# A two-layer conditioned transformer on one core: banks for four of the up chunks, and the order of exponentials and gelus

## The chip, the core and the metric

One core of a Trainium2 chip runs the whole program. The metric is the device time of one execution in microseconds (us). Engines are TensorE (PE, with its weight loads as PEld), VectorE (DVE), ScalarE (ACT), GpSimd (POOL) and SyncE (SP), which only issues DMAs here. They run side by side and wait for each other through semaphores.

## What is computed

64 sequences of 64 tokens with 256 features go through two transformer layers, with 16 heads of 16 features and an MLP of 1024 hidden features. In short, for each layer:

```
xn = layernorm(x);  xm = xn * mul(cond) + add(cond)
x  = x + gate_a * (attention(xm) @ Wproj + bproj)      # layer 1 has no gates; causal in layer 0, padding mask in layer 1
xn = layernorm(x);  xm = xn * mul'(cond) + add'(cond)
x  = x + gate_m * (gelu(xm @ W1 + b1) @ W2 + b2)
```

The products with Wqkv, W1 and W2 are made of three products of a rounded high part and a rest each ("hi" and "lo": hi x hi, hi x lo, lo x hi), which is why xm, the weights and the hidden values exist twice.

## The kernel before, in words

Tokens are worked on in batches of 512 (8 sequences), 8 batches per layer, 16 batch passes in all. `schedule` runs 17 steps. Step n does the attention of pass n and the MLP of pass n - 1 (m in the code) at the same time, so step 0 has attention alone, and step 16 the MLP alone. Steps 1 to 7 have attention and MLP of layer 0, step 8 attention of layer 1 and MLP of layer 0, steps 9 to 15 both of layer 1. Every engine has its own hand-written order of work in a function `step`; nothing reorders it afterwards.

PSUM has eight banks, named in pairs: `bank_s` (scores, and the attention's normed input), `bank_t` (transposed probabilities), `bank_o` (attention output in columns 0 to 271, its transpose from column 384, the projection in columns 0 to 255 of `bank_o[0]`, and values of two token tiles in `bank_o[1]`), `bank_l` (the MLP).

**TensorE** in a step: q, k, the transposes of the MLP's input, v (all through `split_products`, L351); `scores(0)`; `up_first_two` (L465, L470), which makes chunks 0 and 1 of the MLP's hidden layer; `up` for chunks 2 and 3 (L351). A chunk is 128 hidden features by 512 tokens and six matmuls. In a loop over g = 1 to 3 the attention of sequences 2g-2 and 2g-1 (`probs_transposes` L421, `pv` L437, `attn_transpose` L442, `project` L448) alternates with scores of the next pair of sequences (L403, L408), with the up chunks 4 to 7 one at a time (g = 1) and with `down` (L483), whose tile of 128 tokens has 24 matmuls, three for each chunk. The last pair of sequences and `down` tile 3 end the step, with the transposes of the next pass's normed input (`transposes_a`, L337) among them. Chunk c is written to `bank_l[c % 2]`, so `up(c)` waits until ScalarE has read chunk c - 2:

```
wait(pe, gelu_done, MC * m + c - 1)
split_products(bank_l[c % 2][:, :], ...)
```

**ScalarE** in a step: q, k (L908, L914), values (L922), the high part of the MLP's input (L967); `load_gelu` (L942), a tiny activation that brings the gelu table in early; gelu (L947) and the high parts `hidden_hi` (L959) of chunks 0 to 3; exponentials 0 and 1 (`exps`, L926), transposed probabilities read 0 and 1 (L931), exponentials 2 and 3, gelus 4 to 7 with their high parts, and for the rest of the step reads of `probsT` (L931) and `attnT` (L937) and exponentials. Gelu and exponential are in different tables; a change of function between them brings an ACT_TABLE_LOAD. `hid_full` holds four chunks, so `gelu(c)` also waits for GpSimd's `hidden_rest(c - 4)`.

**VectorE**: keys (L701, L703), the MLP's modulation (L644, L650), values 0 and 1 (L713), `rest` (L664), values 2 and 3 (L713), then `shift` for each sequence: a maximum over keys (L724) and the difference from it (L727), ahead of the exponential. Later come `divide` (L733, L737), the additions `add_projection` (L743, L750) and `add_down` (L756, L762), statistics (L616 to L627) and `normalise` (L633) for the next pass. `down` tile 2 and `pv` of the later pairs wait for these additions to have emptied the bank.

**GpSimd**: in a step `residual` "a" of tiles 0 and 1 (L1090, L1092), `hidden_rest` of chunks 0 to 3 (L1110), residual "a" of tiles 2 and 3, residual "m" of tile 0, `hidden_rest` 4 to 7, residual "m" of tiles 1 to 3, and `rstd` (L1073). `down` tile 0 waits chunk by chunk for `hidden_rest`.

Layer 1's weights replace those of layer 0 on the way: in step 7 Wqkv, in step 8 W1, in step 9 W2, each rounded by ScalarE (L973, L978) with the rest made by GpSimd (L1098, L1103).

Of the kernel before, what the change touches and what calls it, by code (L numbers as in the profile page):

```python
# [81 lines left out]
def build(nc, a, out):  # L82
    with ExitStack() as ctx:
# [131 lines left out]

        def down_read(m, tiles):
            return (down_gated if m < NB else mlp_out, NT * m + tiles)
# [103 lines left out]
        def _(pe):  # L321
# [102 lines left out]
            def pv(n, s):  # L424
# [26 lines left out]
            def up(m, l, c):  # L451
                wait(pe, gelu_done, MC * m + c - 1)
                split_products(bank_l[c % 2][:, :], lambda k, w, x: w1[w][:, k, c * P:(c + 1) * P], lambda k, w, x: xm[x][:, k, :]).then_inc(up_done, 1)
# [76 lines left out]
            def step(st):  # L530
# [27 lines left out]
                for g in range(1, BS // 2):  # L558
                    if g == 1:
                        scores(n, l, b, 1)  # L560
                        if st.mlp:
                            up(m, lm, 4)
                    for s in (2 * g - 2, 2 * g - 1):
                        probs_transposes(n, s)
                    if st.mlp and g == 1:
                        up(m, lm, 5)
                    elif st.mlp:
                        down(m, lm, 0 if g == 2 else 2, 0, MC if g == 2 else 4)
                    for s in (2 * g - 2, 2 * g - 1):
                        pv(n, s)  # L570
                    if g < 3:
                        scores(n, l, b, g + 1)
                    if st.mlp and g == 1:
                        up(m, lm, 6)
                    elif st.mlp and g == 2:
                        down(m, lm, 1, 0, 4)
                    elif st.mlp:
                        down(m, lm, 2, 4, 6)
                    for s in (2 * g - 2, 2 * g - 1):
                        attn_transpose(n, s)  # L580
                    if st.mlp and g == 1:
                        up(m, lm, 7)
                    elif st.mlp and g == 2:
                        down(m, lm, 1, 4, MC)
                    elif st.mlp:
                        down(m, lm, 2, 6, MC)
                    project(n, l, g - 1)
# [23 lines left out]
        def _(dve):  # L611
# [214 lines left out]
            def step(st):  # L826
# [25 lines left out]
                shift(n, 1)  # L852
                if n == 0:
                    tables_l1_and_fold()
# [47 lines left out]
        def _(act):  # L902
# [41 lines left out]
            def gelu(m, l, c):  # L944
                wait(act, up_done, MC * m + c + 1)
                wait(act, hid_lo_done, MC * m + c - 3)
                act.activation(hid_full[:, c % 4, :], bank_l[c % 2][:, :], ACT.Gelu, bias=col(f"b1_{l}", c)).then_inc(gelu_done, 1)  # L947
# [46 lines left out]
            def step(st):  # L994
# [19 lines left out]
                if st.mlp:  # L1014
                    load_gelu()
                    gelu(m, lm, 0)
                    gelu(m, lm, 1)
                    hidden_hi(m, 0)
                    hidden_hi(m, 1)
                    gelu(m, lm, 2)  # L1020
                    hidden_hi(m, 2)
                    gelu(m, lm, 3)
# [6 lines left out]
                if st.mlp:  # L1029
                    hidden_hi(m, 3)  # L1030
                if n == NB - 1:
                    act.wait_ge(v_done, NT * NB)
                    weights_hi(stage_wqkv[1], wqkv, wqkv_loaded[1], wqkv_hi[1])
# [3 lines left out]
                for g in range(1, BS // 2):  # L1037
# [4 lines left out]
                    if st.mlp and g == 1:  # L1042
                        gelu(m, lm, 4)
                        gelu(m, lm, 5)
                        hidden_hi(m, 4)
                        hidden_hi(m, 5)
                        gelu(m, lm, 6)
                    read_attnT(n, 2 * g - 2)
                    read_attnT(n, 2 * g - 1)
                    if st.mlp and g == 1:  # L1050
                        hidden_hi(m, 6)
                        gelu(m, lm, 7)
                        hidden_hi(m, 7)
                    if n == NB and g == 1:
                        act.wait_ge(up_done, MC * NB)
                        weights_hi(stage_w1[1], w1, w1_loaded[1], w1_hi[1])
# [11 lines left out]
        def _(pool):  # L1068
# [59 lines left out]
            def step(st):  # L1128
# [16 lines left out]
                if st.mlp:  # L1145
                    for c in range(4):
                        hidden_rest(m, c)
                residual(n, l, b, "a", (2, 3))
                if n == NB + 1:
                    w2_rest(1)  # L1150
                if st.mlp:
                    residual(*st.mlp, "m", (0,))
                    for c in range(4, MC):
                        hidden_rest(m, c)
                    residual(*st.mlp, "m", (1, 2, 3))
# [68 lines left out]
```

## Time and profile before

| what | value |
|---|---|
| median of 3 runs | 882.59 us (882.17 to 884.65) |
| profiled execution, its own time | 882.15 us |
| its span, first to last instruction | 880.4 us |
| TensorE matmul busy | 851.1 us, 97% |
| VectorE, ScalarE, GpSimd busy | 615.1, 551.8, 373.8 us |
| mean granted TensorE clock | 0.994 |

Between the span and the execution's own time lie 1.75 us, and the execution lies 0.44 us under the median. In rows of the timeline the columns are start (us from the span's start), duration, engine, line, operation, tiles with shapes and count, and in brackets the idle time of the engine before it and who ended it. In busy time by stage the columns are the stretch, its length, busy time (and instruction count) of PE, PEld, DVE, ACT and POOL, the granted clock as a share of full speed, the DMA share and GB/s. A row with a count covers several instructions that overlap a little, so the duration is from the first's start to the last's end.

### The profile page before, as it was taken

The numbers are of one execution on the slowest core, as the hardware profiler recorded it, in microseconds if no ns is written. First come the engines' busy times: TensorE is split into PE (matmuls) and PEld (weight loads), VectorE is DVE, ScalarE is ACT, GpSimd is POOL, SyncE is SP. The second block draws the span as 40 slices with busy tenths as digits, with TensorE's granted clock in tenths as the row PEclk, the third lists the DMA queues.
The fourth block names the chain that finished last, engine by engine and source line by source line (L and its number), as shares of the span: only waits on it lengthen the run. The fifth ranks groups of instructions, "written<-read, shape, count | busy, mean of one in ns | idle before, by whom it ended". The sixth has DMA issues, their size and how long they took to land.

```text
span 880.4 us, 19921 instructions
## 1 busy us (share of the span) xinstructions
PE 851.1 (97%) x7572; PEld 738.3 (84%) x7572; DVE 615.1 (70%) x1606; ACT 551.8 (63%) x1025; POOL 373.8 (42%) x404
## 2 busy tenths in 40 slices
PE   7989999999999999999999999999999999999988
PEld 6767988979898897978878788897988879798877
DVE  6866786868778687776958668577675857767550
ACT  4538467493856749376593856848476584847733
POOL 4605537182452817348073451615235061433424
PEclk9989999999999999999999999999999999999999
DMA  9410040300303021031200301010010101000000
GB/s 312 107 36 14 2 133 1 94 4 1 97 2 97 2 61 37 2 96 40 85 1 1 99 2 51 2 52 2 1 52 2 52 1 27 26 1 25 1 25 25
DMA packets 32974, 36.86 MB, mean 42 GB/s; under 512 B 2224, under 2 KB 30640, under 8 KB 32880
## 3 DMA queue, kind: packets, MB, share of 16 engines
q1 hardware_dynamic: 32880, 35.60, 13.9%
q8 instruction: 60, 0.98, 0.5%
q14 instruction: 34, 0.28, 0.1%
HBM read 27.08 MB, written 8.52 MB: 40 GB/s over the span
## 4 chain that ended last, share of the span: by engine, by line
PE 79%; ACT 13%; issue 5%; DVE 3%; DMA 0%; POOL 0%; POOLq 0%; SPq 0%; DVEq 0%; ACTq 0%
PE bank_l L483 20%; PE bank_l L351 11%; PE bank_t L351 8%; PE bank_o L448 6%; PE bank_o L437 6%; PE bank_s L351 5%; PE bank_t L421 5%; ACT probs L926 4%; ACT hid_full L947 4%; PE bank_s L408 3%; PE bank_l L465 3%; PE bank_o L351 3%; ACT L947 2%; PE bank_o L442 2%; PE bank_l L337 2%
## 5 line engine op out<-in xcount | busy, mean ns | idle before, releaser
L1110 POOL TENSOR_TENSOR hid_lo<-hid_full,hid_hi 128x512 fp32r<-128x512 f32 x128 | 162.9, 1299 | 55.5 <-ACT hid_hi L959 55.1
L483 PE MATMUL bank_l<-w_hi,hid_hi 128*128 128x256 f32 x480 | 146.5, 305 | 0.0
L483 PE MATMUL bank_l<-w_hi,hid_lo 128*128 128x256 f32 x480 | 134.0, 279 | 0.0
L483 PE MATMUL bank_l<-w_lo,hid_hi 128*128 128x256 f32 x480 | 133.8, 279 | 0.0
L724 DVE TENSOR_REDUCE row_max<-bank_s 128x8 f32<-128x512 f32 x128 | 87.8, 686 | 52.9 <-PE bank_s L408 52.4
L931 ACT ACTIVATE probsT<-bank_t 128x512 f32<-128x512 f32 x128 | 69.1, 591 | 67.0 <-PE bank_t L421 67.0
L1073 POOL TENSOR_TENSOR rstd_m<-ve_m,half_neg 128x3 f32<-128x3 f32 (+1 forms) x32 | 23.3, 727 | 182.4 <-DVE ve_m L627 182.4
L483 PEld LDWEIGHTS bank_l<-w_hi,hid_hi 128*128 128x128 f32 x480 | 91.0, 189 | 3.1
L351 PE MATMUL bank_l<-xm_hi,w_hi 128*128 128x512 f32 x192 | 83.1, 433 | 9.1 <-ACT hid_full L947 9.1
L727 DVE TENSOR_TENSOR probs<-bank_s,row_max 128x512 f32<-128x512 f32 x128 | 88.5, 691 | 4.4
L483 PEld LDWEIGHTS bank_l<-w_lo,hid_hi 128*128 128x128 f32 x480 | 90.5, 188 | 0.0
L947 ACT ACTIVATE hid_full<-bank_l,cols 128x512 f32<-128x512 f32 x128 | 84.7, 686 | 9.1 <-PE bank_l L470 2.2
L483 PEld LDWEIGHTS bank_l<-w_hi,hid_lo 128*128 128x128 f32 x480 | 90.1, 188 | 0.0
L937 ACT ACTIVATE attnT<-bank_o 128x128 f32<-128x128 f32 x128 | 30.1, 275 | 92.6 <-PE bank_o L442 92.2
L733 DVE RECIPROCAL recip<-bank_o 128x8 f32<-128x8 f32 x128 | 26.2, 205 | 88.3 <-PE bank_o L437 88.3
L437 PEld LDWEIGHTS bank_o<-vals,probsT 128*64 128x64 f32 x2048 | 64.9, 138 | 16.9 <-issue 5.8
L959 ACT ACTIVATE hid_hi<-hid_full 128x512 fp32r<-128x512 f32 x128 | 77.3, 630 | 1.2
L926 ACT ACTIVATE probs<-probs 128x512 f32<-128x512 f32 x128 | 73.8, 626 | 4.9 <-DVE probs L727 4.6
L437 PE MATMUL bank_o<-vals,probsT 128*64 128x34 f32 x2048 | 72.1, 225 | 4.5 <-ACT probsT L931 4.5
L351 PE MATMUL bank_l<-xm_hi,w_lo 128*128 128x512 f32 x192 | 76.0, 396 | 0.0
L408 PEld LDWEIGHTS bank_s<-kpar,qsel 64*128 64x128 f32 x1024 | 67.8, 189 | 1.6
L448 PE MATMUL bank_o<-wproj,attnT 128*128 128x256 f32 x256 | 67.0, 384 | 1.7 <-ACT attnT L937 1.7
(146 smaller groups left out, 1997.3 us busy)
## 6 DMA issues: line engine op xcount, KB each, us to landing
x_in<-in_x SPq DMA_DIRECT2D x8, 512.0 KB, 6.5
gate_a<-gate_table SPq DMA_DIRECT2D x16, 256.0 KB, 4.3
gate_m<-gate_table SPq DMA_DIRECT2D x16, 256.0 KB, 5.1
between_layers<-x_attn SPq DMA_DIRECT2D x8, 512.0 KB, 5.8
x_in<-between_layers SPq DMA_DIRECT2D x8, 512.0 KB, 4.9
out<-x_attn SPq DMA_DIRECT2D x7, 512.0 KB, 3.3
stage<-in_w SPq DMA_DIRECT2D x2, 1024.0 KB, 10.7
early<-in_wada SPq DMA_DIRECT2D x1, 1024.0 KB, 8.1
```

The source lines that it names most:

```text
L351: mm = pe.matmul(out_, lhs(k, w, x), rhs(k, w, x), start=(i == 0), stop=(i == len(passes) - 1))
L408: mm = pe.matmul(bank_s[u][:, at:at + P].rearrange("p (e k) -> p e k", e=2), qsel[r, j, s, :, :].rearrange("p a q -> p (a q)"), kpar[r, j, ...
L437: mm = pe.matmul(bank_o[s % 2][a * S:(a + 1) * S, pp * VW:(pp + 1) * VW], probsT[:, pp % 2, (s % 2 * KT + pp // 2) * P + a * S:(s % 2 * KT ...
L448: mm = pe.matmul(bank_o[0][:, 0:D], attnT[:, k, t * P:(t + 1) * P], wproj[l][:, k, :], start=(k == 0), stop=(k == KT - 1))
L483: mm = pe.matmul(bank[:, 0:D], hid[x][:, c, t * P:(t + 1) * P], w2[w][:, c, :], start=(c == x == w == 0), stop=(c == MC - 1 and x == 1))
L724: dve.tensor_reduce(row_max[:, x % 2, :], src, AX.X, ALU.max).then_inc(max_done, 1)
L727: dve.tensor_tensor(at, src, row_max[:, x % 2, :].unsqueeze(2).to_broadcast([P, H // 2, S]), ALU.subtract).then_inc(shifted, 1)
L926: act.activation(probs[:, s % 4, :], probs[:, s % 4, :], ACT.Exp, scale=SCALE).then_inc(probs_ready, 1)
L931: act.activation(probsT[:, s % 2, :], bank_t[s % 2][:, :], ACT.Copy).then_inc(probsT_ready, 1)
L947: act.activation(hid_full[:, c % 4, :], bank_l[c % 2][:, :], ACT.Gelu, bias=col(f"b1_{l}", c)).then_inc(gelu_done, 1)
L959: act.activation(hid[0][:, c, :], hid_full[:, c % 4, :], ACT.Copy).then_inc(hid_hi_done, 1)
L1110: pool.tensor_tensor(hid[1][:, c, :], hid_full[:, c % 4, :], hid[0][:, c, :].bitcast(F32), ALU.subtract).then_inc(hid_lo_done, 1)
```

## The change

Chunks 2 and 3 of the MLP's hidden layer get the two banks `bank_o`, so that chunks 0 to 3 have a bank each; the waits of `up`, `down` and `pv` are rewritten for it. On TensorE the up chunks 4 and 5, and 6 and 7, run as pairs, after the transposes and after `attn_transpose`, and `down` tile 0 comes in one piece in front of the second pair's transposes. On ScalarE exponentials 0 and 1 come before all gelus and exponentials 2 and 3 after all of them, and `load_gelu` is gone (its function stays and is still used in step 16). On VectorE `shift` 0 and 1 come before values 2 and 3. On GpSimd `hidden_rest` of all eight chunks runs in one row. The rounding of layer 1's Wqkv (step 7) and W1 (step 8) moves on ScalarE to after the `attnT` reads of the second pair; that of W2 (step 9) stays behind exponentials 0 and 1, which now are in front of the gelus. The core of the diff:

```diff
+        def up_bank(c):
+            return bank_o[c - 2] if c in (2, 3) else bank_l[c % 2]
...
             def pv(n, s):
+                if s < 2 and n > 0:
+                    wait(pe, gelu_done, MC * (n - 1) + 3 + s)
...
             def up(m, l, c):
-                wait(pe, gelu_done, MC * m + c - 1)
-                split_products(bank_l[c % 2][:, :], ...
+                if c == 2:
+                    wait(pe, *proj_read(m, NT))
+                elif c == 3 and m < 2 * NB - 1:
+                    wait(pe, v_act, 8 * (m + 1) + 4)
+                    wait(pe, v_dve, 8 * (m + 1) + 4)
+                elif c == 3:
+                    wait(pe, attnT_ready, BS * (m + 1))
+                else:
+                    wait(pe, gelu_done, MC * m + {4: 1, 5: 2, 6: 5, 7: 6}[c])
+                split_products(up_bank(c)[:, :], ...
...
             def down(m, l, t, first=0, end=MC, alone=False):
+                elif first == 0 and not alone:
+                    wait(pe, gelu_done, MC * m + 7 + t)
...
# TensorE's step, behind up 2 and 3
+                scores(n, l, b, 1)
+                both(probs_transposes, 0)
+                    up(m, lm, 4)
+                    up(m, lm, 5)
+                both(pv, 0)
+                scores(n, l, b, 2)
+                both(attn_transpose, 0)
+                    up(m, lm, 6)
+                    up(m, lm, 7)
+                project(n, l, 0)
+                    down(m, lm, 0)
+                both(probs_transposes, 1)
+                    down(m, lm, 1, 0, 4)
+                both(pv, 1)
+                scores(n, l, b, 3)
+                both(attn_transpose, 1)
+                    down(m, lm, 1, 4, MC)
+                project(n, l, 1)
...
# VectorE's step
-                for t in range(NT):
-                    if st.mlp and t == 2:
-                        rest(m, hi_done_m, lo_done_m)
-                    values(n, t)
+                values(n, 0)
+                values(n, 1)
+                if st.mlp:
+                    rest(m, hi_done_m, lo_done_m)
...
                 shift(n, 0)
                 shift(n, 1)
+                values(n, 2)
+                values(n, 3)
...
# ScalarE's step, with an MLP, behind values 3
+                exps(n, 0)
+                exps(n, 1)
+                    gelu(m, lm, 0)
+                    gelu(m, lm, 1)
+                    hidden_hi(m, 0)
+                    hidden_hi(m, 1)
+                    gelu(m, lm, 2)
+                read_probsT(n, 0)
+                read_probsT(n, 1)
+                    gelu(m, lm, 3)
+                    for c in (4, 5):
+                        hidden_hi(m, c - 2)
+                        gelu(m, lm, c)
+                    hidden_hi(m, 4)
+                read_attnT(n, 0)
+                read_attnT(n, 1)
+                    hidden_hi(m, 5)
+                    for c in (6, 7):
+                        gelu(m, lm, c)
+                        hidden_hi(m, c)
+                    exps(n, 2)
+                    exps(n, 3)
...
# GpSimd's step
+                    for c in range(MC):
                         hidden_rest(m, c)
-                    residual(*st.mlp, "m", (1, 2, 3))
+                    residual(*st.mlp, "m", (0, 1))
+                residual(n, l, b, "a", (2, 3))
+                if st.mlp:
+                    residual(*st.mlp, "m", (2, 3))
```

## Rows read from the trace of the kernel before

**Rows 1.** Busy time by stage: steps 3, 7, 8 and 9, each from scores(0) to scores(0).

```profile
175.15:227.17 52.02, 51.50 (x465) 44.76 (x465) 39.38 (x103) 33.57 (x63) 24.46 (x28) 1.00 0.15 40
383.13:436.58 53.45, 51.55 (x466) 44.71 (x466) 40.11 (x104) 35.49 (x65) 28.06 (x30) 1.00 0.18 57
436.58:490.94 54.36, 51.80 (x465) 44.81 (x466) 40.21 (x100) 35.85 (x65) 26.25 (x26) 1.00 0.12 35
490.94:544.84 53.90, 51.57 (x465) 44.74 (x464) 35.84 (x96) 35.92 (x65) 23.16 (x22) 1.00 0.10 31
```

**Rows 2.** Timeline of TensorE: steps 3, 7 and 8, the places with idle time.

```profile
178.33 1.09 PE L470 MATMUL bank_l<-xm_lo,w_hi 128*128 128x512 f32 x4
179.74 0.50 PE L351 MATMUL bank_l<-xm_hi,w_hi 128*128 128x512 f32 x1 [0.32 <-ACT hid_full L947]
...
190.58 0.50 PE L351 MATMUL bank_l<-xm_hi,w_hi 128*128 128x512 f32 x1 [0.21 <-ACT hid_full L947]
...
396.98 1.13 PE L437 MATMUL bank_o<-vals,probsT 128*64 128x34 f32 x32 [0.89 <-ACT probsT L931]
...
475.08 1.09 PE L337 MATMUL bank_s<-ident,xn 128*128 128x128 f32 x8 [1.92 <-DVE xn L633]
```

**Rows 3.** Chain that ended last, in order of time, in step 3: start, us, what.

```profile
192.24 0.22 PE bank_o L442 x2
192.46 1.41 PE bank_l L351 x6
193.86 0.86 PE bank_o L448 x4
194.73 0.87 PE bank_t L421 x8
195.60 2.83 PE bank_l L483 x24
198.43 1.06 PE bank_o L437 x32
...
200.70 1.61 PE bank_l L483 x12
```

**Rows 4.** Timeline of ScalarE in step 3.

```profile
179.00 1.27 ACT L947 ACTIVATE hid_full<-bank_l,cols 128x512 f32<-128x512 f32 x2
180.16 1.15 ACT L959 ACTIVATE hid_hi<-hid_full 128x512 fp32r<-128x512 f32 x2
...
183.55 1.28 ACT L926 ACT_TABLE_LOAD   x1
184.85 1.15 ACT L926 ACTIVATE probs<-probs 128x512 f32<-128x512 f32 x2
...
186.43 1.06 ACT L931 ACTIVATE probsT<-bank_t 128x512 f32<-128x512 f32 x2
```

**Rows 5.** Timeline of VectorE in step 3.

```profile
177.90 1.26 DVE L713 COPY vals<-bank_t 64x128 f32<-64x128 f32 x4
...
181.25 0.69 DVE L727 TENSOR_TENSOR probs<-bank_s,row_max 128x512 f32<-128x512 f32 x1
...
195.22 1.19 DVE L750 TENSOR_TENSOR x_attn<-gated_a,x_in 128x256 f32<-128x256 f32 x1
...
204.84 0.42 DVE L743 TENSOR_TENSOR gated_a<-bank_o,gate_a 128x256 f32<-128x256 f32 x1 [0.58 <-PE bank_o L448]
...
207.73 0.21 DVE L733 RECIPROCAL recip<-bank_o 128x8 f32<-128x8 f32 x1 [0.47 <-PE bank_o L437]
208.16 0.29 DVE L737 TENSOR_TENSOR attn_n<-bank_o,recip 128x128 f32<-128x128 f32 x1 [0.22 <-DVE recip L733]
...
208.60 0.29 DVE L737 TENSOR_TENSOR attn_n<-bank_o,recip 128x128 f32<-128x128 f32 x1
```

**Rows 6.** Timeline of GpSimd in steps 3 and 8.

```profile
192.34 5.22 POOL L1110 TENSOR_TENSOR hid_lo<-hid_full,hid_hi 128x512 fp32r<-128x512 f32 x4
...
469.35 4.88 POOL L1098 TENSOR_TENSOR w_lo<-stage,w_hi 128x1024 fp32r<-128x1024 f32 x2
```

More of the change, by code:

```diff
@@ L557, in step @@
                         up(m, lm, c)
[L558 to L587, printed above, removed]
@@ new lines, in step, with both @@
+                scores(n, l, b, 1)
+                def both(what, g):
+                    for s in (2 * g, 2 * g + 1):
+                        what(n, s)
+                both(probs_transposes, 0)
[9 more added lines that the diff above has]
+                project(n, l, 0)
@@ new lines, in step @@
+                if st.mlp:
+                    down(m, lm, 0)
+                both(probs_transposes, 1)
+                if st.mlp:
+                    down(m, lm, 1, 0, 4)
+                both(pv, 1)
+                scores(n, l, b, 3)
+                both(attn_transpose, 1)
+                if st.mlp:
+                    down(m, lm, 1, 4, MC)
+                project(n, l, 1)
+                both(probs_transposes, 2)
+                if st.mlp:
+                    down(m, lm, 2, 0, 4)
@@ L588, in step @@
+                both(pv, 2)
+                if st.mlp:
+                    down(m, lm, 2, 4, 6)
+                both(attn_transpose, 2)
+                if st.mlp:
+                    down(m, lm, 2, 6, MC)
+                project(n, l, 2)
                 for s in (6, 7):
@@ L946, in gelu @@
                 wait(act, hid_lo_done, MC * m + c - 3)
-                act.activation(hid_full[:, c % 4, :], bank_l[c % 2][:, :], ACT.Gelu, bias=col(f"b1_{l}", c)).then_inc(gelu_done, 1)
+                act.activation(hid_full[:, c % 4, :], up_bank(c)[:, :], ACT.Gelu, bias=col(f"b1_{l}", c)).then_inc(gelu_done, 1)
             def hidden_hi(m, c):
@@ L1013, in step @@
                 values(n, 3)
[L1014 to L1022, printed above, removed]
                 if n == 0:
@@ L1041, in step @@
                     exps(n, 2 * g + 1)
[L1042 to L1047, printed above, removed]
                     read_attnT(n, 2 * g - 2)
                     read_attnT(n, 2 * g - 1)
[L1050 to L1054, printed above, removed]
+                    if n == NB - 1 and g == 2:
+                        act.wait_ge(v_done, NT * NB)
+                        weights_hi(stage_wqkv[1], wqkv, wqkv_loaded[1], wqkv_hi[1])
+                    if n == NB and g == 2:
                         act.wait_ge(up_done, MC * NB)
@@ L1144, in step @@
                 residual(n, l, b, "a", (0, 1))
[L1145 to L1148, printed above, removed]
                 if n == NB + 1:
@@ L1151, in step @@
                 if st.mlp:
-                    residual(*st.mlp, "m", (0,))
-                    for c in range(4, MC):
+                    for c in range(MC):
                         hidden_rest(m, c)
-                    residual(*st.mlp, "m", (1, 2, 3))
+                    residual(*st.mlp, "m", (0, 1))
+                residual(n, l, b, "a", (2, 3))
+                if st.mlp:
+                    residual(*st.mlp, "m", (2, 3))
                 if n == NB - 1:
```

16 lines of the change are left out of this document (9 added, 7 removed).

## The prediction

> **What bounds the kernel now.** I read busy time by stage first [rows 1]. In an ordinary step (step 3, 52.02 us) TensorE's matmuls are busy for 51.50 us at full clock, ScalarE for 33.57, VectorE for 39.38, GpSimd for 24.46. So TensorE sets the pace, and only what stops TensorE can be won. Its timeline [rows 2] shows where: at 179.74 `up(2)` waits for gelu 0 (idle 0.32 by the modelled ends), at 190.58 `up(6)` waits for gelu 4 (idle 0.21). Both are the same thing: two banks for eight chunks, and gelus that come late because ScalarE changes tables four times a step, at 1.28 each [rows 4]. Steps 7, 8 and 9, which bring in new weights, are 1.43, 2.34 and 1.88 us longer than step 3 [rows 1]. In step 7 `pv` waits 0.89 for reads behind a weight rounding on ScalarE; in step 8 the transposes wait 1.92 for VectorE's normalising [rows 2]. VectorE is held there while GpSimd runs its 4.88 us pair on SBUF tiles [rows 6]. The chain of waits gives clean block lengths [rows 3]: 1.41 for an up chunk, 0.86 a projection, 0.87 two transposed sequences, 2.83 a down tile, 1.06 two `pv`, 1.21 the scores (199.49, where `pv` ends, to 200.70), and 1.61 for half a down tile behind scores where a half otherwise takes 2.83 / 2 = 1.41: what follows scores costs 0.20 more. There are 15 steps with both parts, and step 16.
>
> **TensorE's first wait goes.** The last four matmuls in front of `up(2)` begin at 178.33. Six take 1.41 [rows 3], so four take 0.94 and the next could begin at 179.27; it begins at 179.74. That is 0.47. `bank_o[0]` has been free since the last projection's addition in the step before, and `bank_o[1]` since the first two value tiles were copied. Both lie in front of 179.27: values 2 and 3, later in VectorE's order than the first two, begin at 177.90 [rows 5]. So the new waits cost nothing. The second wait (at least 0.21; with the refill of the pipe I take 0.25) goes if gelu 4 comes in time, which the next part works out. Two pairs of up chunks in place of four single blocks save something at the seams; no row shows scores followed by transposes, or a projection followed by down. Bounds: -0.1, if these seams are worse, and +0.6, if the 0.20 behind each of three scores vanishes. I take +0.1, as the 0.20 is nearest to a cost of leaving the scores, whoever follows. **Sum: 0.47 + 0.25 + 0.1 = 0.82 a step**, if nothing new stops TensorE.
>
> **Does something new stop it?** I lay step 3 out anew, in its own times. TensorE: from 179.27 two up chunks to 182.09, scores 183.30, transposes (with 0.20) 184.37, up 4 and 5 187.19, `pv` 188.25, scores 189.46, attention transposes 189.88, up 6 191.29, up 7 192.70, projection 193.56, down 0 196.39, then transposes of sequences 2 and 3.
>
> VectorE: the second difference ends at 181.94 now; the value copies (1.26) move behind it [rows 5], so it ends at 180.68. The copies end at 181.94, and the transposes, which wait for them, want them at 183.5: covered by 1.5.
>
> ScalarE: exponential 1 ends at 180.68 + 0.67 = 181.35, with no table load, as the last table used in the step before is the exponential's. The load ends at 182.65, gelus 0 and 1 take 1.16 to the next start, their high parts 1.15, gelu 2 0.65, the two reads 1.06 [rows 4]: they end at 186.7. The first `pv` wants them at 187.19, so 0.5 is to spare. `up(4)` wants gelu 0 (done 183.35) at 184.4. Gelu 3 ends about 187.2, and the second half of `pv` wants it at 187.7. Gelus 4 and 5 with high parts between them, at about 0.58 an instruction, are done by 189.5, in front of up 6 and 7. Then ScalarE follows TensorE: up 7 ends 192.8, gelu 7 and its high part 1.35, 194.15; the load 195.45; exponentials 2 and 3 at 196.1 and 196.6. TensorE wants them at 196.39 and 196.8: to spare 0.2 each. This is the thinnest place of the change.
>
> GpSimd: a `hid_lo` is 5.22 / 4 = 1.31 [rows 6]. The last follows the last high part: 195.5. Down 0 wants it at 193.56 + 7/8 x 2.83 = 196.0. To spare 0.5. The residual additions move behind it, to 204.6 in layer 0, in front of what needs them.
>
> VectorE again, later: scores(3) ends at 196.39 + 0.87 + 1.41 + 1.06 + 1.21 = 200.94, before at 200.70, so VectorE's long run of maxima, additions and statistics starts 0.24 later, while TensorE wants its end 0.8 earlier. From 200.70 to 208.89, the end of the sixth sequence's `attn_n`, it had idled 0.58 at 204.84 and 0.47 + 0.22 at the two rows of `divide` [rows 5]; without these it ends at 208.89 + 0.24 - 1.27 = 207.85. TensorE wants it at 200.94 + 0.20 + 0.22 (attention transposes, 192.24 to 192.46) + 1.41 + 0.86 + 0.87 + 1.41 + 1.06 + 0.71 = 207.7. So 0.15 is late there, and an addition on SBUF tiles that meets a running GpSimd instruction took 1.19 against 0.42 [rows 5], which the residuals moved to 204.6 make likelier. I charge 0.25 for steps 1 to 6 (bounds 0 and 0.8) and nothing in layer 1, where gates and with them two instructions a pair are missing.
>
> **The special steps.** Step 7: the Wqkv rounding leaves the front, so 1.43 + 0.82 are won; but GpSimd's share (two instructions of 768 columns, 4.88 x 768 / 1024 = 3.7 us [rows 6]) now starts behind all residual additions, at about 204.6 of step 3, and runs beside VectorE's SBUF additions in front of the `divide` that TensorE waits for. VectorE waits for one such instruction or two, less what it has to spare: I charge 1.5 (bounds 0.5 and 2.5): net 0.75. Step 8: GpSimd's W1 share still follows the same statistics, at the same time of the step, so normalising ends where it did: net 0 (bounds -0.5 and 0.8). Step 9: W2's rounding (two instructions of twice the columns of a high part, 2 x 1.15 less the fixed part, about 2.0 [rows 4]) now delays gelu 0 from 183.35 to 185.35, where `up(4)` wants it at 184.4: 0.95 plus the refill of the pipe, about 1.1, and `pv` 0.4 more. 1.88 + 0.82 - 1.5 = 1.2. Step 16: `up(2)` no longer waits, 0.45, with the same end behind GpSimd. Step 0 keeps its order but for two value tiles: 0. The DMAs of the weights start on the same events of the step as before, and no row shows a wait for them: 0.
>
> **Sum:** 6 x (0.82 - 0.25) + 6 x 0.82 + 0.75 + 0 + 1.2 + 0.45 = 10.7 us. The profiled execution took 882.15, 0.44 under the median, so 871.5 against its own time and 871.9 against the median; I say 871.5.
>
> **A rule of the skill against the rows.** Rows: a load of 1.28 at 183.55, and the exponential starts at 184.85, 1.30 later, so a change of table costs ScalarE 1.30 [rows 4]. The Trainium skill (ScalarE: Activation LUTs, What ACT_TABLE_LOAD costs) puts a switch at about 2.66 us, a load of 1283 ns and a drain of 1380 ns. By the trace there is no drain behind or ahead of this load, so two loads fewer free ScalarE 2.6 us a step, not 5.3. Neither is a gain by itself, because ScalarE is not the bound; it matters for how late the exponentials are.
>
> **Rivals.**
> 1. *Seams and margins are worse than laid out* (chance 0.27). The places with 0.2 to spare (exponentials 2 and 3) or less than nothing (the `divide` in layer 0) each miss by 0.2 to 0.4 more in every step. 15 x 0.4 = 6 less: 877.5. For it: four hand-overs lie within 0.5 us. Against: none of the durations in the layout depends on its neighbours, and ScalarE is busy for only 33.57 of 52.02 us [rows 1].
> 2. *The wait only moves* (0.09). Exponentials 2 and 3, behind all gelus, come 0.8 later than laid out, and TensorE stands in front of the second transposes for what it no longer stands in front of `up(2)`: 882, no change. That is also what comes if the change does not do what it says, say if the up chunks wait in `bank_o` for the projection's addition instead.
> 3. *Slower by the exponentials* (0.04). The same place, but over 1.05 late (0.2 to spare plus 0.82 won) the step is longer than before. ScalarE would have to take 1.3 more from up 7 to exponential 3, whose instructions I count at 3.9. At 1.3 late, 15 x 0.25 = 4 more: 886.
> 4. *Slower by loads that hold ScalarE for twice their length* (0.02). If a load cost another 1.28 where its neighbour has not ended, `pv` stands 1.28 - 0.5 = 0.78 and the exponentials 1.28 - 0.2 = 1.08: 1.86 - 0.82 = 1.04 a step, 15.6 in all: 898. Against it speaks the 1.30 from start to start [rows 4]. The skill's figure of that same page would say about the same, as an estimate; I give it the 0.02 as no load in the rows stands behind a gelu in front of a first exponential with idle time.
>
> **Chances.** The forecast as laid out has 0.58, with its own range of 867 to 875. Faster by over 0.3% (under 880): 0.58 + 0.27 = 0.85. Within 0.3%, which is about what a measurement of this kernel can tell from no change: 0.09. Slower: 0.06. The range goes down to 866, where the seams give their 0.6 in part and the layer 0 charge is nothing, and up to 879.5, through rival 1: 0.04 lies below, about 0.16 above.
>
> **What the new profile would show.** Right: no idle at the chunk after 178.33; `up` as two runs of 12; two table loads a step; steps of about 51.2 to 51.4 us, in layer 1 shorter than in layer 0; step 8 still 54 us with its wait for `xn`; step 9 with a wait of over 1 us for gelu 0 at `up(4)`. Wrong: idle on TensorE ahead of the second transposes (ended by ScalarE L926), ahead of `pv` (L931), or in down 0 (ended by GpSimd L1110) in every step. Over 1 us of these together a step makes the forecast wrong in sign.

## The result and the profile after

| | before | after |
|---|---|---|
| median of 4 runs | 882.47 us (882.17 to 884.65) | 869.66 us (868.68 to 872.27) |
| profiled execution, own time and span | 882.15, 880.4 | 869.75, 867.8 |
| ScalarE busy | 551.8 us | 509.6 us |
| mean granted TensorE clock | 0.994 | 0.992 |

The ratio is 0.9857 (0.9834 to 0.9881), so the change is worth 12.8 us; 871.5 was forecast.

Busy time by stage after, for steps 3, 7, 8, 9 and for step 12 of layer 1 (columns as in [rows 1]):

```profile
172.54:223.99 51.45, 51.25 (x467) 44.95 (x467) 38.99 (x103) 30.89 (x60) 24.63 (x28) 1.00 0.17 41
377.96:432.47 54.51, 52.79 (x467) 46.20 (x467) 41.05 (x104) 32.78 (x62) 28.59 (x30) 0.97 0.18 57
432.47:487.65 55.18, 52.48 (x465) 46.52 (x465) 41.20 (x100) 32.94 (x62) 26.31 (x26) 0.97 0.12 35
487.65:540.14 52.49, 51.34 (x466) 44.97 (x467) 35.93 (x96) 33.09 (x62) 23.17 (x22) 1.00 0.10 30
641.80:692.56 50.76, 50.76 (x467) 44.86 (x467) 35.86 (x96) 31.16 (x60) 18.59 (x20) 1.00 0.08 23
```

In step 12 TensorE is busy for all of 50.76 us. Steps 7 and 8 became longer than they were, and the granted clock has dropped there. Step by step, as lengths from scores(0) to scores(0):

| steps | before | after | gained in all | forecast |
|---|---|---|---|---|
| 0 | 43.31 | 41.94 | 1.37 | 0 |
| 1 to 6, mean | 51.99 | 51.35 | 3.9 | 3.4 |
| 7 | 53.45 | 54.51 | -1.06 | +0.75 |
| 8 | 54.36 | 55.18 | -0.82 | 0 |
| 9 | 53.90 | 52.49 | 1.41 | 1.2 |
| 10 to 14, mean | 52.00 | 50.79 | 6.0 | 4.1 |
| 15 and 16, to the span's end | 75.53 | 73.76 | 1.77 | 1.27 |

The sum is 12.6, the difference of the spans. Step 0 does the same work in both; what differs is how long it stays at half clock after a wait of TensorE late in it: from 60 to 62 us the granted clock is 0.50 before and 0.75 after, from 62 to 64 us 0.54 and 1.00. Over the profiles of this study step 0 took 40.5 to 43.4 us, whatever the kernel. So in this pair of profiles its 1.37 isn't the change's, and 11.2 is, where 10.7 was forecast.

The chain that ended last, after, in order of time, in step 3 (start, us, what; before it was [rows 3]):

```profile
176.82 2.80 PE bank_o L355 x12
...
181.85 2.80 PE bank_l L355 x12
...
187.30 2.81 PE bank_l L355 x12
...
198.41 0.68 DVE row_max L748
...
205.44 0.30 DVE attn_n L761
205.78 0.33 PE bank_o L448
```

The up chunks 2 and 3 follow chunk 1 with no gap, and chunks 4 to 7 are two runs of 12. But further on the chain leaves TensorE and runs over VectorE, from a maximum to the `divide` of sequences 4 and 5: in layer 0 VectorE is the one that is late. TensorE's timeline shows what is left of waits (step 3, steps 7 and 8, step 9; against [rows 2]):

```profile
175.73 1.10 PE L484 MATMUL bank_l<-xm_lo,w_hi 128*128 128x512 f32 x4
176.66 0.40 PE L355 MATMUL bank_o<-xm_hi,w_hi 128*128 128x512 f32 x1
...
205.34 0.77 PE L448 MATMUL bank_o<-ident,attn_n 128*128 128x128 f32 x2
...
412.28 0.92 PE L448 MATMUL bank_o<-ident,attn_n 128*128 128x128 f32 x2 [1.61 <-DVE attn_n L761]
...
470.54 1.95 PE L341 MATMUL bank_s<-ident,xn 128*128 128x128 f32 x8 [2.70 <-DVE xn L657]
...
497.99 0.50 PE L355 MATMUL bank_l<-xm_hi,w_hi 128*128 128x512 f32 x1 [1.03 <-ACT hid_full L973]
```

Read the first two lines together: four matmuls from 175.73, the next at 176.66, which is 0.93, where before 1.41 lay between those places. At 205.34 two small matmuls take 0.77 that have taken 0.44 elsewhere: the second waited for `attn_n` between them. Steps 7 and 8 have one large wait each, both ended by VectorE. ScalarE in step 3, after (against [rows 4]):

```profile
178.18 0.64 ACT L952 ACTIVATE probs<-probs 128x512 f32<-128x512 f32 x1 [0.69 <-DVE probs L751]
178.83 1.28 ACT L973 ACT_TABLE_LOAD   x1
180.13 1.27 ACT L973 ACTIVATE hid_full<-bank_l,cols 128x512 f32<-128x512 f32 x2
...
182.90 1.09 ACT L957 ACTIVATE probsT<-bank_t 128x512 f32<-128x512 f32 x2
...
191.51 1.28 ACT L952 ACT_TABLE_LOAD   x1
192.81 1.16 ACT L952 ACTIVATE probs<-probs 128x512 f32<-128x512 f32 x2
```

There are two table loads a step, 1.28 each, and the next activation starts 1.30 after either (178.83 to 180.13, 191.51 to 192.81). Over the execution there were 61 loads at L926, L942 and L947 before; there are 31 at L952, L968 and L973 now.

### The profile page after: what moved, and what is told of

The parts are those of the page before. It is cut to its first block, busy times and chain, and to the rows that moved or that the text cites. A ratio compares the mean times of both kernels' runs of the same rounds, so it can differ in the third digit from the quotient of the medians.

```text
span 867.8 us, 19919 instructions
## 1 busy us (share of the span) xinstructions
PE 845.8 (97%) x7572; PEld 743.1 (86%) x7572; DVE 614.3 (71%) x1606; ACT 509.6 (59%) x980; POOL 375.5 (43%) x404
## 4 chain that ended last, share of the span: by engine, by line
PE 86%; DVE 7%; issue 3%; ACT 2%; POOL 1%; DMA 0%; POOLq 0%; DVEq 0%; SPq 0%; ACTq 0%
PE bank_l L499 17%; PE bank_l L355 9%; PE bank_t L355 8%; PE bank_o L355 7%; PE bank_o L443 7%; PE bank_s L412 6%; PE bank_o L454 6%; PE bank_t L425 6%; PE bank_s L355 5%; PE bank_l L479 4%; PE bank_s L407 2%; PE bank_o L448 2%; PE bank_s L341 2%; PE bank_l L484 2%; PE bank_l L341 2%
## 5 line engine op out<-in xcount | busy, mean ns | idle before, releaser
L499 PE MATMUL bank_l<-w_hi,hid_hi 128*128 128x256 f32 x480 | 148.4, 309 | 0.0
L952 ACT ACTIVATE probs<-probs 128x512 f32<-128x512 f32 x128 | 75.8, 632 | 46.1 <-DVE probs L751 46.0
L985 ACT ACTIVATE hid_hi<-hid_full 128x512 fp32r<-128x512 f32 x128 | 81.5, 650 | 1.2
L973 ACT ACTIVATE hid_full<-bank_l,cols 128x512 f32<-128x512 f32 x96 | 65.6, 699 | 10.5 <-PE bank_l L355 7.4
L412 PE MATMUL bank_s<-kpar,qsel 64*128 64x128 f32 x1024 | 67.5, 272 | 0.0
L425 PE MATMUL bank_t<-ident,probs 128*128 128x128 f32 x512 | 67.5, 275 | 0.0
```

The costliest lines, as they stand in the source:

```text
L412: mm = pe.matmul(bank_s[u][:, at:at + P].rearrange("p (e k) -> p e k", e=2), qsel[r, j, s, :, :].rearrange("p a q -> p (a q)"), kpar[r, j, ...
L425: mm = pe.transpose(bank_t[x % 2][:, i * P:(i + 1) * P], probs[:, x % 4, i * P:(i + 1) * P], ident[:, :])
L499: mm = pe.matmul(bank[:, 0:D], hid[x][:, c, t * P:(t + 1) * P], w2[w][:, c, :], start=(c == x == w == 0), stop=(c == MC - 1 and x == 1))
L952: act.activation(probs[:, s % 4, :], probs[:, s % 4, :], ACT.Exp, scale=SCALE).then_inc(probs_ready, 1)
L985: act.activation(hid[0][:, c, :], hid_full[:, c % 4, :], ACT.Copy).then_inc(hid_hi_done, 1)
```

## Experiments

Ten kernels were run, each the changed kernel (869.66) with one edit unless told otherwise. Ratios are against the kernel before; differences "from the change" are of medians.

**1. VectorE's order undone.**

```diff
+                values(n, 2)
+                values(n, 3)
...
                 shift(n, 1)
-                values(n, 2)
-                values(n, 3)
```

> Changed kernel with VectorE's part alone undone: values 2 and 3 in front of the first maximum and difference again. Theory (the early exponentials carry the order of everything behind them): exponentials, gelus and the first reads come 1.26 us later in each of 15 steps; in step 3 of the changed kernel the reads end at 183.99 and TensorE wants them at 184.59, 0.60 to spare, so 0.65 us a step of waiting at the first pv, about 10 us in all: 879.5 us. Rival (VectorE's order is idle time of ScalarE moved about, as ScalarE stands idle for 2.0 us there anyway): no change, 869.7 us.

Measured: 884.95 us, ratio 1.0029 (1.0014 to 1.0043), 15.3 above the change; layer 1's steps take 51.77, 0.97 more. TensorE's timeline in a step of layer 1:

```profile
663.76 0.50 PE L355 MATMUL bank_l<-xm_hi,w_hi 128*128 128x512 f32 x1 [0.31 <-ACT hid_full L973]
...
666.93 1.33 PE L443 MATMUL bank_o<-vals,probsT 128*64 128x34 f32 x32
```

The kind was right, the size too small. `up(4)` now waits for gelu 0, which costs 0.56 with the refill and which I had not laid out, besides 0.19 at the first `pv` and 0.2 at its second half. The late exponentials push the table load, and so all gelus: three hand-overs (gelu 0 to `up(4)`, and the reads to both halves of `pv`) are lost by one late start.

**2. Up chunks 4 to 7 as single blocks in their old places.**

```diff
                 scores(n, l, b, 1)
...
+                    up(m, lm, 4)
...
-                    up(m, lm, 4)
                     up(m, lm, 5)
...
                 scores(n, l, b, 2)
...
+                    up(m, lm, 6)
                 both(attn_transpose, 0)
...
-                    up(m, lm, 6)
                     up(m, lm, 7)
```

> Changed kernel with TensorE's up chunks 4 to 7 as single blocks in the places that they had before; all waits and banks stay new. Theory (0.42 us a step of the gain are seams between blocks of different kinds, of which two are saved here, and up 4 now stands at the point where gelu 0 ends): 0.2 to 0.35 us a step more, 3 to 5 us in all: 873 to 875 us. Rival (the pairs save nothing, and what the layout lacked came from the projection followed by a down tile): within 1 us of the changed kernel, 869 to 871 us.

Measured: 883.49 us, 1.001 (0.9995 to 1.0024), 13.8 above the change; both expectations missed. TensorE, then ScalarE, in the same step of layer 1:

```profile
674.61 0.39 PE L499 MATMUL bank_l<-w_hi,hid_hi 128*128 128x256 f32 x1 [0.16 <-POOL hid_lo L1143]
```

```profile
669.73 0.45 ACT L965 ACTIVATE attnT<-bank_o 128x128 f32<-128x128 f32 x2 [1.43 <-PE bank_o L448]
```

ScalarE stands 1.43 in front of its read of `attnT`, because `attn_transpose` now comes behind `up(6)`, and the high parts of chunks 5 to 7 are queued behind that read. They come late, GpSimd's rests after them, and `down` tile 0 stops in 15 steps. So the order on TensorE also gives ScalarE its inputs in the order in which ScalarE takes them. A step of layer 1 grew by 0.90, and the rows of this one part it. `up(4)`, which now stands directly behind the scores, waits 0.22 for gelu 0. `down` tile 0 takes 3.46 instead of 3.02, and the transposes behind it, whose exponentials are late too, 0.93 instead of 0.80. Chunks 4 to 7 take 6.05 as single blocks and 5.87 as pairs, and the transposes and `attn_transpose` give 0.10 of these 0.18 back. So the pairs are worth about 0.1 a step by themselves; the rest of the 0.90 is waits.

**3. One more ScalarE instruction in front of exponentials 2 and 3** (a copy of 512 columns whose output nobody reads).

```diff
+                    act.wait_ge(ident_loaded, 16)
+                    act.activation(idle_out[:, :, :], ident[:, :].unsqueeze(1).to_broadcast([P, 4, P]), ACT.Copy)
                     exps(n, 2)
```

> Changed kernel with one ScalarE instruction more (a copy of 512 columns, about 0.6 us) in front of exponentials 2 and 3 in every step with an MLP. Theory (this is the thinnest place of the change: exponential 2 ends about 0.15 us before TensorE wants it): 0.4 to 0.5 us of waiting a step in front of the second pair's transposes, 6 to 7.5 us in all: 876 to 877.5 us. Rival (ScalarE is idle for 2 us shortly behind, so there is cover for it): no change, 869.7 us.

Measured: 874.1 us (872.31 to 874.77), 0.9901 (0.9885 to 0.9917), 4.4 above the change. Busy time by stage, steps 3 and 12, TensorE's second transposes in step 3, and the copy in step 12:

```profile
174.14:225.62 51.48, 51.27 (x467) 44.90 (x467) 38.55 (x103) 31.40 (x61) 24.60 (x28) 1.00 0.14 40
643.82:695.14 51.32, 51.11 (x465) 44.91 (x465) 35.83 (x96) 31.68 (x61) 18.59 (x20) 1.00 0.08 23
```

```profile
195.59 1.18 PE L426 MATMUL bank_t<-ident,probs 128*128 128x128 f32 x8 [0.21 <-ACT probs L953]
```

```profile
662.67 0.62 ACT L1075 ACTIVATE idle_out<-ident 128x512 f32<-128x512 f32 x1
```

Layer 1's steps grew by 0.54. The copy overlaps its neighbours, and moves the table load back by only 0.51: the last high part starts at 662.13 and the load at 663.29, 1.16 later, where the changed kernel has 0.65 (660.11 to 660.76). So the whole delay reached TensorE, and at this place there was next to nothing to spare (under 0.1). Layer 0's steps grew by only 0.04, though the same wait stands in them. There TensorE waits for VectorE later anyway, and a delay in front of a wait comes out of that wait. That was the first sign that VectorE costs layer 0 more than the 0.25 I had charged. Step 7 even fell, from 54.51 to 53.04; the part on step 7 comes back to it.

**4. Statistics one pair of sequences earlier on VectorE,** so that less is queued ahead of the `divide` of sequences 4 and 5.

```diff
                     if g == 1 and st.nxt and n > 0:
-                        for t in range(NT - 1):
+                        for t in range(NT):
                             tile_stats_a(n + 1, t)
+                        for part in range(2):
+                            variances_a(n + 1, part)
...
-                    if g == 2 and st.nxt and n > 0:
-                        tile_stats_a(n + 1, NT - 1)
-                        for part in range(2):
-                            variances_a(n + 1, part)
```

> Changed kernel with VectorE's statistics and variances of the next pass moved from between the second projection's addition and the divide of sequences 4 and 5 to VectorE's idle time of 4.4 us behind the first projection's addition. Theory (in layer 0 VectorE is 0.56 us late at that divide in each of six steps, in step 7 1.61 us with a lower clock behind it, and in step 8 the W1 share on GpSimd starts behind these statistics and holds the normalising): 3.4 us in steps 1 to 6, 2 to 3 in step 7, 2 to 4 in step 8, so 860 to 862.5 us. Rival (VectorE is held by GpSimd's instructions on SBUF tiles, whatever the order of its own): the waits stay but for 0.2 a step, 867 to 869 us.

Measured: 860.48 us (860.06 to 860.98), 0.975 (0.9737 to 0.9764), 9.2 below the change. Steps 3, 7, 8 and 9 by stage:

```profile
173.08:223.86 50.78, 50.78 (x465) 44.85 (x465) 39.62 (x103) 30.74 (x60) 24.81 (x28) 1.00 0.16 43
376.28:428.20 51.92, 51.42 (x465) 44.95 (x464) 41.03 (x104) 32.75 (x62) 28.64 (x30) 1.00 0.19 61
428.20:479.34 51.14, 51.03 (x465) 44.97 (x464) 38.27 (x100) 33.01 (x62) 26.30 (x26) 1.00 0.12 38
479.34:531.84 52.50, 51.35 (x465) 45.05 (x465) 36.19 (x96) 33.02 (x62) 23.13 (x22) 1.00 0.10 30
```

Layer 0's steps are now as short as layer 1's (50.80 against 50.77), and steps 7 and 8 lose 2.6 and 4.0. The same instructions run on VectorE; only their place changed. This shows that all three hang on their place in VectorE's queue, and that the charge in layer 0 had been 0.56 a step. In step 8 the way leads through GpSimd, whose W1 rest follows these statistics: it starts 29.07 into the step instead of 32.36, and is done before `normalise`, which takes 1.37 for its four instructions instead of 3.40.

**5. The banks undone** (all chunks in `bank_l`, each waiting for the gelu two before it).

```diff
-            return bank_o[c - 2] if c in (2, 3) else bank_l[c % 2]
+            return bank_l[c % 2]
...
+                wait(pe, gelu_done, MC * m + c - 1)
```

> Changed kernel with chunks 2 and 3 back in the two MLP banks, so that every up chunk from 2 on waits for the gelu two before it; all orders stay new. Theory (the banks are what allows the late gelus: gelu 0 ends at 180.8 of step 3 of the changed kernel, where up 2 starts at 176.66 now): about 4.3 us of waiting a step, less 0.5 in layer 0 where VectorE was late anyway, 15 steps: 930 to 936 us. Rival (the orders do the work, the second wait costs the 0.5 us that it cost before): 877 us.

Measured: 972.67 us, 1.1024 (1.1006 to 1.1043). Steps take 58.0. TensorE at `up(2)` in step 3, and busy time by stage behind it:

```profile
195.98 0.79 PE L355 MATMUL bank_l<-xm_hi,w_hi 128*128 128x512 f32 x1 [4.04 <-ACT hid_full L965]
```

```profile
196.00:200.00 4.00, 4.00 (x10) 3.13 (x11) 0.00 (x0) 2.23 (x4) 2.50 (x2) 0.50 0.02 4
```

The theory gave 930 to 936. Step 3 is 6.7 longer than in the changed kernel. `up(2)` starts 5.13 behind the last four matmuls of chunk 1 instead of 0.93, which is 4.20 and as laid out. The second line is what I had left out: TensorE is busy for 4.00 us at a granted clock of 0.50, which is 1.2 GHz, and gets 10 matmuls done. Chunks 2 and 3 take 5.25 instead of 2.89, 2.36 more, and so I was some 37 us under. The price of a long wait is the wait and the slow stretch behind it.

**6. ScalarE's order around the gelus undone** (table load and gelus 0 to 3 in front of exponentials 0 and 1, exponentials 2 and 3 in front of gelus 4 to 7).

```diff
                 values(n, 3)
+                    load_gelu()
+                    gelu(m, lm, 0)
...
                 read_probsT(n, 1)
+                exps(n, 2)
+                exps(n, 3)
```

> Changed kernel with ScalarE's order of before around the gelus (early table load, gelus 0 to 3 ahead of exponentials 0 and 1, exponentials 2 and 3 behind the first reads, four table loads a step); banks and the other orders stay new. Theory (TensorE's transposes now stand directly behind the second scores and want exponentials 0 and 1 at 8.2 us into a step, where the old order has them at 10.3 to 10.9): 2.1 to 2.4 us of waiting a step, 902 to 906 us. Rival (with a bank each the gelus no longer hold TensorE, and the order of ScalarE matters little): 870 to 876 us.

Measured: 898.67 us, 1.0182 (1.0168 to 1.0197). In step 3 the first transposes wait for exponentials:

```profile
186.53 1.17 PE L425 MATMUL bank_t<-ident,probs 128*128 128x128 f32 x8 [1.68 <-ACT probs L952]
```

Layer 1's steps grew by 1.75, about this wait. Place and engine are as expected, the time is 3 us under.

**7. GpSimd's order undone** (`hidden_rest` 4 to 7 behind residuals again).

```diff
-                    for c in range(MC):
+                    for c in range(4):
                         hidden_rest(m, c)
-                    residual(*st.mlp, "m", (0, 1))
                 residual(n, l, b, "a", (2, 3))
+                    residual(*st.mlp, "m", (0,))
+                    for c in range(4, MC):
+                        hidden_rest(m, c)
...
```

> Changed kernel with GpSimd's order of before (residuals a 2, 3 and m 0 between the rests of chunks 3 and 4). Theory (the rest of chunk 7 is what down tile 0 wants last, and it comes three tiles of residuals later: 3 x 1.5 us in layer 0, 3 x 0.73 in layer 1): 3.6 to 4.3 us of waiting a step in layer 0 and about 2.2 in layer 1, less the 0.5 by which VectorE was late in layer 0: 910 to 918 us. Rival (GpSimd is busy for 43% only, there is room): 870 us.

Measured: 922.95 us, 1.0454 (1.0434 to 1.0473). `down` tile 0 stops for the rests, 29.4 us in 45 waits. In step 3:

```profile
206.67 0.39 PE L499 MATMUL bank_l<-w_hi,hid_hi 128*128 128x256 f32 x1 [1.39 <-POOL hid_lo L1141]
206.89 0.28 PE L499 MATMUL bank_l<-w_lo,hid_hi 128*128 128x256 f32 x1
...
207.89 0.58 PE L499 MATMUL bank_l<-w_hi,hid_hi 128*128 128x256 f32 x1 [0.60 <-POOL hid_lo L1141]
208.27 0.41 PE L499 MATMUL bank_l<-w_lo,hid_hi 128*128 128x256 f32 x1
```

The same matmul takes 0.28 in the second line and 0.41 in the fourth: here too the clock fell behind the waits, and its mean over the execution was 0.972. I take that as the reason why the time lies 5 us above what the waits alone had let me expect.

**8. GpSimd's rests of new weights in pieces of 256 columns.**

```diff
-                    pool.tensor_tensor(w[1][:, k, :], ...
+                    for at in range(0, stages.shape[-1], D):
+                        i = pool.tensor_tensor(w[1][:, k, at:at + D], ...
+                    i.then_inc(lo, 1)
```

> Changed kernel with GpSimd's rests of layer 1's Wqkv and W1 made in pieces of 256 columns instead of 768 and 1024 in one instruction, same sum. Theory (a VectorE instruction on SBUF tiles stands until the running GpSimd instruction ends, so the wait is as long as that instruction): steps 7 and 8 lose most of their waits of 1.61 and 2.70 and the stretch at half clock behind them, 1 to 2.5 us and 2.5 to 4 us: 863.5 to 866.5 us. Rival (VectorE stands until GpSimd stops issuing such instructions at all): 869.7 us or more.

In the changed kernel, VectorE's additions and normalising in step 8, and GpSimd beside them:

```profile
465.38 2.11 DVE L786 TENSOR_TENSOR x_attn<-gated_m,x_attn 128x256 f32<-128x256 f32 x1
467.41 3.40 DVE L657 TENSOR_SCALAR xn<-x_in,mv_a,rstd_a 128x256 f32<-128x256 f32 x4
```

```profile
464.83 4.86 POOL L1129 TENSOR_TENSOR w_lo<-stage,w_hi 128x1024 fp32r<-128x1024 f32 x2
```

And with pieces:

```profile
463.72 0.47 DVE L786 TENSOR_TENSOR x_attn<-gated_m,x_attn 128x256 f32<-128x256 f32 x1
464.11 3.03 DVE L657 TENSOR_SCALAR xn<-x_in,mv_a,rstd_a 128x256 f32<-128x256 f32 x4
```

```profile
463.17 6.12 POOL L1130 TENSOR_TENSOR w_lo<-stage,w_hi 128x256 fp32r<-128x256 f32 x8
```

Measured: 865.76 us (865.02 to 866.75), 0.9812 (0.9799 to 0.9826), 3.9 below the change; step 7 fell from 54.51 to 52.62, step 8 from 55.18 to 52.36. An addition of 0.42 took 2.11 beside GpSimd's long instruction and 0.47 beside short ones. The time is inside what the theory gave. So the length of GpSimd's instructions is what the addition stood for. `normalise` gained less: its four instructions take 3.03 instead of 3.40, and 1.38 in step 6 of the changed kernel, where no GpSimd instruction runs beside them. The pieces take 6.12 instead of 4.86 in all.

**9. Earlier statistics (4), and W2's rounding in front of exponentials 0 and 1** in step 9.

```diff
+                if n == NB + 1:
+                    act.wait_ge(down_done, NT * NB)
+                    w2_rounded(1)
                 exps(n, 0)
                 exps(n, 1)
...
-                if n == NB + 1:
-                    act.wait_ge(down_done, NT * NB)
-                    w2_rounded(1)
```

> The kernel with early statistics (860.48 us), with the rounding of layer 1's W2 in step 9 moved in front of exponentials 0 and 1, where ScalarE stands idle for 2.1 us. Theory (in step 9, 52.50 us against 50.76 in its neighbours, two instructions of 1.99 us together delay gelu 0, which TensorE wants): step 9 falls to about 51, 858.5 to 859.2 us. Rival (the weights have not landed or GpSimd's rest of W2 is what holds the step): no change, 860.5 us.

Measured: 858.93 us (858.28 to 861.04), 0.9734 (0.9713 to 0.9755), 1.6 below the fourth. The two ratios' intervals overlap; what shows the gain is the step: step 9 went from 52.50 to 50.78, which is an ordinary step. ScalarE idles there for VectorE's first difference, and the 2.0 us of rounding fit into it. This is the fastest version of the study, 10.7 under the change and 24 under the kernel before.

**10. All three: 9 and the pieces.**

> The same with GpSimd's rests in pieces of 256 columns as well. Theory (steps 7 and 8 of the kernel with early statistics stand at 51.92 and 51.14 us, and what is left in step 7 is VectorE held by the Wqkv rest): 0.7 to 1.3 us less than the run beside it, 857.3 to 858.5 us. Rival (with the statistics early these instructions meet nothing that matters): the same as the run beside it.

Measured: 862.04 us (857.88 to 862.14), 0.9754 (0.9729 to 0.9779). A gain of 0.7 to 1.3 was expected, and none came: its interval overlaps that of the ninth, and step 7 took 52.62 (51.87 without pieces), step 8 51.44 (51.13). Once the statistics are early VectorE has the time to wait for a long instruction, and the pieces' longer sum stays: in step 7 they take 4.74 instead of 4.01, and VectorE stands 1.50 in front of `normalise` for the `rstd` that GpSimd makes behind them.

## Why the prediction came out as it did

**TensorE's two waits go: held.** The first gave 0.48 for 0.47, and 0.11 more that the sum had not: chunks 2 and 3, which had to start anew behind the wait, took 3.00 and take 2.89. No chunk waits in `bank_o`. The second wait gave 0.28 for 0.25.

**A third wait, put at nothing.** Before the change TensorE stood a little in every step for exponentials 0 and 1 as well. The rows of its matmuls do not mark it as idle time, those of its weight loads do. Before, in step 3, and in step 12 of the second experiment, where the transposes have the same neighbours (up 4 and up 5) and early exponentials:

```profile
185.53 0.94 PEld L421 LDWEIGHTS bank_t<-ident,probs 128*128 128x128 f32 x8 [0.35 <-ACT probs L926]
```

```profile
663.05 1.04 PEld L425 LDWEIGHTS bank_t<-ident,probs 128*128 128x128 f32 x8
```

Exponential 0 ended at 185.48 and exponential 1 at 186.00 (the row at 184.85 in [rows 4]), and the loads for their transposes began 0.05 behind each. Chunk 4 and the transposes took 1.58 and 0.93 there, and take 1.51 and 0.80 in the experiment. That is 0.20 a step, in all 15 steps, which the early exponentials won. The step of the prediction that failed is the reading of [rows 2], that `up(2)` and `up(6)` are the places where TensorE stops.

**The seams: held.** From the last matmuls of chunk 1 to the third transposes TensorE took 26.31 in step 3 (178.33 to 204.64) and takes 25.11 (175.73 to 200.84), 1.20 less. Without 0.48, 0.11, 0.28 and 0.20 this leaves 0.13 for the seams, where I had 0.1. The parts are larger than their sum. The pairs save 0.20, and a projection followed by `down` takes 0.67 where one followed by transposes took 0.86. Against it, the transposes behind scores take 0.05 more, the two `attn_transpose` 0.13 and the first half of `down` tile 1 0.07. So layer 1's steps gained 1.2 where I had 0.82, and most of the difference is the third wait and the start behind the first.

**The layout of the margins: held but for one.** Gelu 0 is done at 180.82, `up(4)` wants it at 181.61. The reads of `probsT` end at 183.99 and `pv` begins at 184.59, so 0.6 is to spare (0.5 laid out). Exponentials 2 and 3 had 0.2 laid out and have next to nothing: the third experiment delayed them by 0.51 and lost 0.54 a step. That this place cost nothing was a matter of less than 0.1 us. One note is missing in the layout: that the reads, gelus and rests also hang on where TensorE puts `attn_transpose` (second experiment).

**Layer 0's charge: mis-sized.** 0.25 taken, 0.56 measured, inside the bounds of 0 to 0.8. The cause was the named one, VectorE's run up to the `divide` of sequences 4 and 5, as the fourth experiment shows by removing it. In layer 0 this error and the third wait nearly cancel (0.64 a step measured, 0.57 forecast).

**Step 7: failed.** Net +0.75 was forecast, -1.06 came. The rounding on ScalarE did leave the front, and the collision that I charged with 1.5 came as named: GpSimd's Wqkv rest stands beside VectorE's addition:

```profile
407.74 0.41 DVE L767 TENSOR_TENSOR gated_a<-bank_o,gate_a 128x256 f32<-128x256 f32 x1
408.18 1.61 DVE L774 TENSOR_TENSOR x_attn<-gated_a,x_in 128x256 f32<-128x256 f32 x1
```

```profile
407.49 3.98 POOL L1129 TENSOR_TENSOR wqkv_lo<-stage,wqkv_hi 128x768 fp32r<-128x768 f32 x2
```

TensorE idles 1.61, and is 1.64 later at this place than in step 6. Then comes what I had not: after the wait the granted clock falls, and 3.7 us further on it is 1.53 later still. Busy time by stage, before the wait's end and behind it, in step 7, and behind the wait of step 8:

```profile
411.00:412.00 1.00, 0.00 (x0) 0.00 (x0) 0.93 (x6) 0.00 (x0) 0.90 (x2) 1.00 0.00 0
413.00:414.00 1.00, 1.00 (x6) 1.00 (x6) 0.97 (x3) 0.28 (x1) 0.00 (x0) 0.50 0.96 311
471.00:472.00 1.00, 1.00 (x6) 1.00 (x6) 0.90 (x3) 0.00 (x0) 0.00 (x0) 0.50 0.06 16
```

The third experiment has the same wait in step 7, a little shorter, and behind it the clock stays at 1.00; its step takes 53.04 instead of 54.51, which would have been a gain of 0.4:

```profile
414.05 0.77 PE L449 MATMUL bank_o<-ident,attn_n 128*128 128x128 f32 x2 [1.16 <-DVE attn_n L762]
```

**Step 8: failed, by the clock alone.** Net 0 was forecast, since normalising would end where it did, and -0.82 came. Normalising did so, and even better: it ends 38.34 into the step instead of 38.77. Before, its rows were

```profile
470.69 1.32 DVE L762 TENSOR_TENSOR x_attn<-gated_m,x_attn 128x256 f32<-128x256 f32 x1
471.94 3.41 DVE L633 TENSOR_SCALAR xn<-x_in,mv_a,rstd_a 128x256 f32<-128x256 f32 x4
```

and after (eighth experiment) 2.11 and 3.40. The addition starts earlier in the step and stands longer for the same GpSimd instruction. TensorE arrives about 1.1 earlier, so its wait for `xn` is 2.70 where it was 1.92 [rows 2]; that much was in the forecast. But behind 1.92 the clock had stayed at 1.00, and behind 2.70 it is at half for some 3 us, which makes the step another 1.70 longer. What failed in both steps is one thing, the price of a wait: I counted it at its length, and the stretch at half clock behind it cost 1.5 and 1.7 more. Both steps together missed by 2.6 us.

Of that collision the Trainium skill (SBUF — State Buffer, Who interferes with whom) says that a VectorE instruction with both inputs in SBUF contends with GpSimd's reads, and that whichever starts first keeps the pair of ports until it ends. The trace agrees: the first of GpSimd's two instructions started at 464.83 and ended at 467.21, and VectorE's addition, which began at 465.38 and takes 0.42 alone, ended at 467.49.

**Step 9: held.** 1.41 for 1.2, with the wait of 1.03 at `up(4)` for gelu 0. **Step 16:** one wait less, and with step 15 1.77 for 1.27; 0.4 of the difference is step 15's, as in the others of layer 1.

**The table loads: held.** ScalarE's busy time fell by 42.2 us, of which 30 loads are 38.5. The Trainium skill (ScalarE: Activation LUTs, What ACT_TABLE_LOAD costs) would put a drain of 1380 ns beside each; here too the next activation starts 1.30 after the load's start, so the measurement decides against it in this kernel.

**The sum is close by luck in part.** 11.2 came for 10.7. The ordinary steps and steps 9 and 16 gained 3.1 more than forecast, mostly through the third wait and the start behind the first, and steps 7 and 8 lost 2.6 more, through the clock. Neither had been in the prediction.

**The rivals.** The first came at one of its two places: VectorE in layer 0 missed by 0.3 more a step. The exponentials had no spare, but were not late, and the third wait outweighed VectorE's part. The wait did not move to the exponentials, and no load held ScalarE twice. Experiments 1, 5, 6 and 7 show what the parts are worth to each other: undoing VectorE's order alone costs 15 us, the banks 103, ScalarE's order 29, GpSimd's 53, each more than the 12.8 that all of them bring, and the kernel is then slower than before.

## What to carry to other kernels

Lay out a hand-over in time on every engine, but look for waits in the rows of TensorE's weight loads too: 0.20 a step stood there that the rows of its matmuls did not mark. Price a wait of TensorE by more than its length: behind waits of 1.61 and 2.70 a stretch at half clock cost 1.5 and 1.7 us more. When a change gains by an order, look for what the new order made late; here moving the last statistics on VectorE one pair of sequences forward was worth 9.2 us, beside the change's own 12.8. Errors that cancel make a good total and a poor model: compare step by step, not sum by sum.

## What the runs showed of the hardware

A wait of TensorE can cost much more than its length: with 4.04 of idle time step 3 of the fifth experiment became 6.7 us longer. Idle times of 1.61 and 2.70 us were followed by some 3 to 4 us at 0.50 of the clock (a projection of four matmuls took 1.88 instead of 1.03), that of 4.04 by some 5 us. Idle times of 1.16 (third experiment, step 7) and 1.92 (before the change [rows 2]) were followed by a clock of 1.00. So length alone doesn't decide it; what else does, these runs don't settle.

VectorE's 0.42 us additions took 0.89, 1.61 and 2.11 beside a GpSimd instruction on SBUF tiles, and each ended about 0.3 behind that instruction (202.39, 409.79 and 467.49 against 202.11, 409.51 and 467.21).

Step 0, whose work is the same in these kernels, took between 40.5 and 43.4 us in their profiles by how long the granted clock stayed at half. A difference of 1 or 2 us between two profiles is therefore not read as a change's before the stages are compared.
